# A block of L2's shared expert computed in the routing stage, the experts' stores issued by tile, and L3's gathers issued ahead of the scatters

### What is the reference?

```python
x = x + _L0_ffn_ref(_L0_cond_ref(x, cond_1024, ...), ...)
x = x + _L1_ffn_ref(_L1_cond_ref(cond_1024, x, ...), ...)
x = x + _L2_ffn_ref(_L2_cond_ref(x, cond_1024, ...), ...)
x = x + _L3_ffn_ref(_L3_cond_ref(x, cond_1024, ...), ...)

# _L2_cond_ref: 512 steps
    def step(prev_h, xw):
        next_h = jnp.tanh(prev_h @ Wh + xw)
        return (next_h, next_h)

# _L2_ffn_ref: 7 experts, top 2, a capacity of 732 rows, F = 1024
    h = _layernorm(x, ln_g, ln_b).reshape(Tn, D)
    top_vals, top_idx = jax.lax.top_k(h @ Wr, TOP_K)
    ...
    xe = jnp.zeros((E_ROUTED, CAPACITY, D), h.dtype).at[idx, pos_c].set(h[tok], mode='drop')
    a = jnp.einsum('ecd,edf->ecf', xe, W1)
    b = jnp.einsum('ecd,edf->ecf', xe, W3)
    ye = jnp.einsum('ecf,efd->ecd', jax.nn.silu(a) * b, W2)
    ...
    shared = jax.nn.silu(h @ W1s) * (h @ W3s) @ W2s
    out = routed + SHARED_SCALE * shared

# _L3_ffn_ref: 16 experts, each takes 64 tokens of each of 8 batch rows
    vals, idx = jax.lax.top_k(pv, K)
    tok = x[bidx, idx]
    h = jax.nn.relu(jnp.einsum('bekd,edo->beko', tok, w1) + b1b)
    h = jax.nn.relu(jnp.einsum('bekd,edo->beko', h, w2) + b2b)
    h = jnp.einsum('bekd,edo->beko', h, w3) + b3b
    outputs = jnp.zeros((B, S, O), x.dtype).at[bidx, idx].add(h * vals[..., None])
```

### Which lines change?

Three things. The scan keeps seven of the shared expert's eight blocks; the weights of the shared expert now stay in SBUF through `l2_ffn`, and the routing stage computes the eighth block for all 4096 tokens in eight units of 512 tokens, two units ahead of the ranking matmuls and six behind them. The experts' second set of weight buffers is that of the shared expert, so expert 1's weights are loaded when the eighth block is through. SyncE stores an expert's rows in six transfers, tile by tile, where ScalarE issued one. In `l3_ffn` GpSimd issues the gathers of expert e+3 ahead of the scatters of e-2, where it was the scatters of e and then the gathers of e+3.

```diff
-def layer2_scan(nc, sem, xT, cT, ident, hN, scores, Wx, Wh, bias, h0, Wr, ln_g, ln_b, W1s, W3s, W2s):
+def layer2_scan(nc, sem, xT, cT, ident, hN, scores, Wx, Wh, bias, h0, Wr, ln_g, ln_b,
+                shared_w, FC):
 
     STEPS = 32
     COLS = STEPS * B
     NCH = T // STEPS
     CT = COLS // P
     HALF = COLS // 2
-    E, F = Wr.shape[1], W1s.shape[1]
-    FC = F // P
+    E = Wr.shape[1]
...
-def l2_ffn(nc, sem, xT, ident, hN, scores, out, a):
+def l2_ffn(nc, sem, xT, cT, ident, hN, scores, shared_w, first_f, out, a):
...
+    WIDE = 512
+    WIDES = N // WIDE
+    OWN = FC - first_f
+    UNITS = WIDES * OWN
...
-        w1, w3, w2 = sb("w1", [P, 2, KC, F]), sb("w3", [P, 2, KC, F]), sb("w2", [P, 2, FC, D])
+        w1s, w3s, w2s = (tile for tile, _ in shared_w)
+        w1, w3, w2 = ((sb(n, shape), other) for n, shape, other in (
+            ("w1", [P, KC, F], w1s), ("w3", [P, KC, F], w3s), ("w2", [P, FC, D], w2s)))
...
-                for e in range(2):
-                    load_w13(sp, e)
-                    load_w2(sp, e)
+                load_w13(sp, 0)
+                load_w2(sp, 0)
                 sp.wait_ge(zeroed, 16)
+                sp.wait_ge(ab_pre, UNITS)
+                load_w13(sp, 1)
+                sp.wait_ge(o_pre, WIDES)
+                load_w2(sp, 1)
...
+                def up(u):
+                    c, f = u // OWN, first_f + u % OWN
+                    if u >= 2:
+                        pe.wait_ge(hid_ready, u - 1)
+                    for w, dst in ((w1s, a_ps), (w3s, b_ps)):
+                        for k in range(KC):
+                            last = nc.tensor.matmul(dst[u % 2][:], w[:, k, f * P:(f + 1) * P],
+                                                    cT[:, k, c * WIDE:(c + 1) * WIDE], start=(k == 0), stop=(k == KC - 1))
+                    last.then_inc(ab_pre, 1)
+
+                def down(u):
+                    c, f = u // OWN, first_f + u % OWN
+                    if f == first_f and c:
+                        pe.wait_ge(x_ready, c)
+                    pe.wait_ge(hid_ready, u + 1)
+                    for k in range(KC):
+                        last = nc.tensor.matmul(o_ps[k][:], w2s[:, f, k * P:(k + 1) * P], hid[:, u % 2, :],
+                                                start=(f == first_f), stop=(f == FC - 1))
+                    if f == FC - 1:
+                        last.then_inc(o_pre, 1)
+
                 m = masks.rearrange("p t j e -> p (t j e)")
+                up(0)
+                up(1)
                 pe.wait_ge(masked, 1)
                 nc.tensor.matmul(t_ps[:], same.rearrange("p t b -> p (t b)"), m, start=True, stop=True)
                 nc.tensor.matmul(r_ps[:], lower.rearrange("p t b -> p (t b)"), m, start=True,
                                  stop=True).then_inc(ranked, 1)
                 pe.wait_ge(of_b_ready, 1)
-                nc.tensor.matmul(b_ps[:, 0, :], earlier[:], of_b[:], start=True, stop=True)
-                nc.tensor.matmul(b_ps[:, 1, :], every[:], of_b[:], start=True, stop=True).then_inc(b_pre, 1)
+                pe.wait_ge(tot_read, 1)
+                nc.tensor.matmul(t_ps[:, 0:JE], earlier[:], of_b[:], start=True, stop=True)
+                nc.tensor.matmul(t_ps[:, JE:2 * JE], every[:], of_b[:], start=True, stop=True).then_inc(b_pre, 1)
+                for u in range(2, UNITS):
+                    down(u - 2)
+                    up(u)
+                for u in range(UNITS - 2, UNITS):
+                    down(u)
...
+                for u in range(UNITS):
+                    act.wait_ge(ab_pre, u + 1)
+                    if u:
+                        act.wait_ge(silu_ready, u)
+                    nc.scalar.activation(sig[:], a_ps[u % 2][:], ACT.Sigmoid).then_inc(sig_ready, 1)
...
-                ch.link(nc.vector.tensor_copy(tot[:], t_ps[:].rearrange("p (t r) -> p r t", r=JE)))
+                nc.vector.tensor_copy(tot[:], t_ps[:].rearrange("p (t r) -> p r t", r=JE)).then_inc(tot_read, 1)
+                dve.wait_ge(tot_read, 1)
...
+                def shared(u):
+                    dve.wait_ge(sig_ready, u + 1)
+                    nc.vector.tensor_tensor(silu[:, u % 2, :], a_ps[u % 2][:], sig[:], ALU.mult).then_inc(silu_ready, 1)
+                    dve.wait_ge(silu_ready, u + 1)
+                    if u >= 2 and (u - 2) % OWN == OWN - 1:
+                        dve.wait_ge(o_pre, (u - 2) // OWN + 1)
+                    nc.vector.tensor_tensor(hid[:, u % 2, :], b_ps[u % 2][:], silu[:, u % 2, :],
+                                            ALU.mult).then_inc(hid_ready, 1)
+
+                def add(c):
+                    dve.wait_ge(o_pre, c + 1)
+                    for k in range(KC):
+                        x = xT[:, k, c * WIDE:(c + 1) * WIDE]
+                        last = nc.vector.tensor_tensor(x, o_ps[k][:], x, ALU.add)
+                    last.then_inc(x_ready, 1)
+
+                for u in range(UNITS):
+                    shared(u)
+                    if u >= OWN and u % OWN == min(1, OWN - 1):
+                        add(u // OWN - 1)
+                add(WIDES - 1)
...
+                def store(e):
+                    for r in range(RT):
+                        sp.wait_ge(y_done, e * RT + r + 1)
+                        sp.dma_start(ye[e * CAP + r * RP:e * CAP + (r + 1) * RP, :], y[:, r, :]).then_inc(y_out, 16)
+
                 for e in range(E):
                     if e >= 2:
                         sp.wait_ge(ab_pre, (e - 1) * UP)
@@ -1846,8 +1922,11 @@
                                  ).then_inc(s_rows[e % 2], 16)
                     if e >= 2:
                         load_w13(sp, e)
-                        sp.wait_ge(y_pre, (e - 1) * RT)
+                        store(e - 2)
                         load_w2(sp, e)
+                store(E - 2)
+                store(E - 1)
+                sp.wait_ge(y_out, E * RT * 16)
...
                 act.preload_act_table(ACT.Sigmoid)
-                act.nop().then_inc(y_out, 16)
                 for e in range(E):
                     for f in range(FC):
                         for h in range(2):
                             act.wait_ge(ab_pre, e * UP + (f * 2 + h + 1))
                             nc.scalar.activation(sig[:, h, :], a_ps[h][:], ACT.Sigmoid).then_inc(sig_ready, 1)
 
-                    act.wait_ge(y_out, e * 16 + 16)
+                    if e:
+                        act.wait_ge(y_out, e * (RT * 16))
                     for r in range(RT):
                         act.wait_ge(y_pre, e * RT + (r + 1))
                         nc.scalar.activation(y[:, r, :], y_ps[r % 2][:], ACT.Copy).then_inc(y_done, 1)
-                    act.wait_ge(y_done, e * RT + RT)
-                    act.dma_start(ye[e * CAP:(e + 1) * CAP, :].rearrange("(t p) d -> p t d", p=RP), y[:]
-                                  ).then_inc(y_out, 16)
-                act.wait_ge(y_out, E * 16 + 16)
...
@@ -2244,10 +2319,11 @@
 
                 for e in range(3):
                     gather(e)
-                for e in range(E):
-                    scatter(e)
+                for e in range(E + 2):
                     if e + 3 < E:
                         gather(e + 3)
+                    if e >= 2:
+                        scatter(e - 2)
                 for p in range(2):
                     pool.wait_ge(added[p], E // 2 * MOVED)
...
+            F = a["L2_ffn_W1s"].shape[1]
+            shared_w = [(inner.enter_context(nc.sbuf_tensor(f"shared_{n}", shape, F32)), a[f"L2_ffn_W{n}s"])
+                        for n, shape in (("1", [P, KC, F]), ("3", [P, KC, F]), ("2", [P, F // P, D]))]
             run_stage(nc, layer2_scan, xT, cT, ident, hN, scores, a["L2_cond_Wx"], a["L2_cond_Wh"],
-                      a["L2_cond_b"], a["condT"], a["L2_ffn_Wr"], a["L2_ffn_ln_g"], a["L2_ffn_ln_b"],
-                      a["L2_ffn_W1s"], a["L2_ffn_W3s"], a["L2_ffn_W2s"])
-            run_stage(nc, l2_ffn, xT, ident, hN, scores, out, a)
+                      a["L2_cond_b"], a["condT"], a["L2_ffn_Wr"], a["L2_ffn_ln_g"], a["L2_ffn_ln_b"], shared_w,
+                      7)
+            run_stage(nc, l2_ffn, xT, cT, ident, hN, scores, shared_w, 7, out, a)
         run_stage(nc, lstm_scan, xT, cT, ident, a["L3_cond_Wx"], a["L3_cond_Wh"], a["L3_cond_b"], a["condT"])
```

More of the change, by code:

```diff
@@ L1398, in layer2_scan @@
         g_bc, b_bc, wr = sb("g_bc", [P, D]), sb("b_bc", [P, D]), sb("wr", [P, KC, E])
-        w1, w3, w2 = sb("w1", [P, KC, F]), sb("w3", [P, KC, F]), sb("w2", [P, FC, D])
+        w1, w3, w2 = (tile for tile, _ in shared_w)
         sig, silu, hid = sb("sig", [P, COLS]), sb("silu", [P, 2, COLS]), sb("hid", [P, 2, COLS])
@@ L1438, in _ @@
             sp.dma_start(b_bc[:], ln_b.unsqueeze(0).broadcast_to([P, D])).then_inc(f_loaded, 16)
-            for tile, w in ((w1, W1s), (w3, W3s), (w2, W2s)):
+            for tile, w in shared_w:
                 sp.dma_start(tile[:], chunks(w)).then_inc(f_loaded, 16)
@@ L1670, in l2_ffn @@
```

(29 more changed lines are left out.)

### What does the profiler show before the change?

The page is one execution under the profiler, slowest core; times in us unless marked ns, Lnnn a source line. Parts: engine busy times, 40 slices in busy tenths (PEclk is TensorE's granted clock), DMA queues, the critical chain, the costliest instruction groups (busy, mean ns, idle before and its releaser), DMA issues. The chain is left out here.

```text
span 5546.8 us, 203685 instructions
## 1 busy us (share of the span) xinstructions
PE 4668.2 (84%) x84710; PEld 3945.5 (71%) x84710; DVE 2446.6 (44%) x13761; ACT 1573.8 (28%) x9151; POOL 610.8 (11%) x597
## 2 busy tenths in 40 slices
PE   6775558999999999679999459965999999998655
PEld 5775137888888888568888336654999999997333
DVE  1113864455555555234444313325565565655211
ACT  2222222333333333222222001101444444444111
POOL 0000000121121201300100310013000000000244
PEclk6555565799999999869999779985555555555877
DMA  0000010243343434600000212212000000000333
GB/s 36 2 2 17 0 48 3 91 140 129 135 138 137 142 120 153 214 30 2 2 2 2 106 54 71 68 39 83 4 4 4 4 4 4 4 4 16 83 81 66
DMA packets 136913, 311.54 MB, mean 56 GB/s; under 512 B 17522, under 2 KB 104846, under 8 KB 120420
## 3 DMA queue, kind: packets, MB, share of 16 engines
q0 software_dynamic: 41856, 188.63, 10.7%
q1 hardware_dynamic: 89042, 104.96, 5.9%
q10 hardware_dynamic: 5138, 5.25, 0.3%
HBM read 238.61 MB, written 63.71 MB: 55 GB/s over the span
## 5 line engine op out<-in xcount | busy, mean ns | idle before, releaser
L319 PE MATMUL l_ifg<-l_lo,l_wp 128*128 128x8 f16 x12288 | 569.4, 169 | 3.1 <-DVE l_lo L414 3.0
L319 PE MATMUL l_ifg<-l_hi,l_wp 128*128 128x8 f16 x12288 | 559.9, 169 | 13.5 <-DVE l_hi L409 11.3
L319 PEld LDWEIGHTS l_ifg<-l_hi,l_wp 128*128 128x128 f16 x12288 | 451.1, 105 | 110.8 <-DVE l_hi L409 110.8
L319 PEld LDWEIGHTS l_ifg<-l_lo,l_wp 128*128 128x128 f16 x12288 | 462.4, 105 | 5.1 <-DVE l_lo L414 4.2
L363 ACT ACTIVATE l_s_if<-l_ifg 128x16 f32<-128x16 f32 x1024 | 187.4, 183 | 667.4 <-PE l_ifg L319 605.3
L1018 PE MATMUL l_ps_h<-l_rowsT,l_wbuf 128*128 128x128 f32 x1920 | 343.7, 298 | 24.2 <-issue 16.6
L398 DVE TENSOR_TENSOR l_fc<-l_s_if,l_cell 128x8 f32<-128x8 f32 x1024 | 171.4, 167 | 359.8 <-ACT l_s_if L363 358.3
L298 PE MATMUL l_ifg<-x_T,l_wx 128*128 128x128 f32 x768 | 293.9, 489 | 20.2 <-DVE l_wx L383 20.2
L1028 PE MATMUL l_ps_y<-l_wbuf,l_hid 128*128 128x256 f32 x960 | 298.1, 407 | 4.7 <-DVE l_y L1234 4.7
L1018 PEld LDWEIGHTS l_ps_h<-l_rowsT,l_wbuf 128*128 128x128 f32 x1920 | 271.1, 196 | 35.6 <-issue 20.9
L118 PE MATMUL l_pre<-l_hi,l_wp 128*128 128x8 f16 x4096 | 196.2, 171 | 105.8 <-ACT l_hi L211 105.8
(11 more groups left out here) (411 smaller groups left out, 11166.3 us busy)
## 6 DMA issues: line engine op xcount, KB each, us to landing
l2f_w<-in_L_ffn_W_dram SPq DMA_DIRECT2D x21, 1024.0 KB, 13.8
l_rows<-l_expert_in SPq DMA_DIRECT2D x120, 128.0 KB
l_expert_out<-l_y SPq DMA_DIRECT2D x120, 128.0 KB
l3f_w<-in_L_ffn_w_dram SPq DMA_DIRECT2D x48, 256.0 KB, 3.0
expert_in<-l2r_zeros SPq DMA_DIRECT2D x1, 5124.0 KB, 17.2
l2e_rows<-expert_in SPq DMA_DIRECT2D x7, 732.0 KB
expert_out<-l2e_y ACTq DMA_DIRECT2D x7, 732.0 KB
x_T<-in_xT_dram SPq DMA_DIRECT2D x1, 4096.0 KB, 12.9
```

The lines of the kernel that those rows point to most:

```text
L319: last = nc.tensor.matmul(sums(p, g, m)[:, at:at + B], wp[:, part, k, cols(g, m)], state[j][:, k], start=False, stop=True, skip_group_chec ...
```

### What were the times without the change?

| what | value |
|---|---|
| time, median of 3 runs | 5554.3 us (5542.16 to 5558.44) |
| the profiled execution: time, span | 5548.52 us, 5546.8 us |
| mean granted clock of TensorE | 0.745 of full speed |
| busy share of the span | PE 84%, DVE 44%, ACT 28%, POOL 11% |
| L2 scan, 2700 to 2740 us | PE busy 38.81 of 40 us, granted clock 1.00 |
| L2 scan, tail behind the last step, 3099 to 3108 us | four matmul records of the shared expert (two matmuls) every 0.86 us |
| L2 routing, 3140 to 3220 us | PE busy 0, POOL busy 60.79 of 80 us, granted clock 0.50 |
| L2's 64 scatters | 62.5 us busy, 976 ns each |
| L2 experts, 3300 to 3700 us | PE busy 384.25 of 400 us, granted clock 1.00 |
| load of one matrix of an L2 expert, 1 MB | 13.8 us from issue to landing |
| L3 experts, 5200 to 5300 us | PE busy 63.27 of 100 us, POOL 41.59, granted clock 0.83 |

### What was expected?

It took L3's closed loop of scatters and gathers as the biggest term, with TensorE 97% busy in the L2 scan: 117 (L3) + 29 (scan) + 3 (store) - 4 (moved block) = 145 us off 5554, so 5409 us, range 5375 to 5450.

### Did it help?

The edit saved 3.1% of the run time.

The kernel after takes 5376.3 us (median of 4 runs, 5373.5 to 5391.5), the kernel before 5556.4 us in 4 runs; the ratio is 0.9686 (95% interval 0.966 to 0.9711).

A forecast was written before the change was run, and what follows sets the result against it.

The forecast's parts named there:

- The loop in L3: L3 experts: one chain of scatters, gathers, turning and finishing holds each 22.9 us round; TensorE waits 9.8 us for rows.
- The rival: L3, from a follow-up's forecast: delaying scatters by two experts frees the engines; one place gives 18 us rounds, about 5445 us.
- The new round in L3: L3 experts after the reorder: 14.5 us a round, saving 8.4 us times 14 rounds, 117 us.
- The scan: L2 scan: six matmuls fewer a chunk save 1.7 us in each of 14 chunks, 2.6 us in both tail chunks: 29 us.
- The moved block: Routing: 48 matmuls, 41 us at full clock, mostly run while TensorE idles; 4 us charged for waits and later weights.
- The store: End of the last L2 expert: storing by tiles ends its store about 3 us sooner.

### Why was the prediction right, and where its terms were off?

The main cause of the outcome is the order of GpSimd's transfers in L3. With that order alone, and nothing else changed, the kernel took 5414.0 us instead of 5550.1, ratio 0.9761 (0.9745 to 0.9777): 136 of the 180 us. With only the L2 changes (the moved block and the split store) it took 5507.5 us, 43 us less than before. The prediction said 5409 us, 5375 to 5450; 5376.3 us was measured, 1.3 us inside the lower edge, because two terms were too small. That it fell inside at all is partly luck: the gain in the scan differs from one profiled execution to the next by more than that, 27.4 us in one and none in another.

**The loop in L3: right.** L3's rows are gathered and its results scattered by GpSimd. The prediction read one closed chain: the results of an expert release its scatters, the next gathers stand behind them in program order, their rows hold back a transpose, and behind the transpose stands the matmul that makes the next results. Its mark in the profile of before was that TensorE waited 9.8 us in each round of 22.9 us for gathered rows. With the gathers moved ahead that wait is gone from the trace. The rival, that the delay of the scatters freed the engines, is ruled out: with the gathers just one place earlier and the scatters not delayed, the kernel took 5380.2 us.

**The new round in L3: too long, the term 117 us instead of 136.** The prediction took 14.5 us a round, from TensorE's own 13.1 us and GpSimd's 13.0 us plus something for mutual waits. Measured were 11.57 us for TensorE and 12.83 us for GpSimd. The failed step is that TensorE's 13.1 us were read at a mean granted clock of 0.80 to 0.83, a clock that went up to 1.00 when the waiting went: the eight records of the transposes took 1.97 us in before and 1.04 us in after, and in after it is 1.00 over 120 us. Over the whole stage TensorE was busy 216.9 us before and 186.8 us after for the same matmuls. Mutual waits were few: nine rounds of 11.6 us, then three of 12.8 to 12.9 us in which results waited for earlier scatters to land. So TensorE paces the stage, at 11.7 us an expert from the first result to the last, and GpSimd's longer round shows mostly behind it: with a quarter of the scatters left out the stage took 216.5 us instead of 227.3.

Two smaller errors went the other way. The term was taken 14 times, but TensorE waited for rows in only 13 rounds. And from the last result to the end 24.7 us passed in after, 18.6 us in before, which took 6 us back. From the first result to the last the two traces differ by 142 us (318.2 and 176.0), and 142 less 6 are the 136.

By the Trainium skill, "TensorE: Matmul & The Clock Gate", section "HAM oscillation — how this bites in real kernels", a TensorE whose waits for transfers return in every round falls back to the lower clock each time and pays for it on top of the wait. The trace of before agrees: in the round at 5240 us TensorE stops at 5243 us, and when it starts again at 5252 us the granted clock is 0.50 and is back at 1.00 by 5256 us. Over 120 us the clock was 0.80 with 72.43 us busy before, and 1.00 with 117.62 us busy after.

**The scan: the sum came near, by two errors that cancel, and by luck.** The prediction counted 1.7 us a chunk for 14 chunks and 5.2 us in the tail, 29 us. Up to the start of routing 25.6 us were gained, 5.2 of them in the tail behind the last chunk. At the full clock a chunk lost 2.31 us, not 1.7, since its last step fell by 1.06 us where 0.43 was counted. But the prediction took the full clock for granted: in the profiled execution the clock fell to 1.2 GHz for 3 us or more behind a chunk's light steps, 6 of 13 chunks were longer than 41.7 us, and 12.4 us went back (554.0 us instead of 13 times 41.66). Of the four other profiled executions with the same scan, three had 4, 7 and 8 longer chunks of 13. In the fourth, of the kernel with only the L2 changes, every chunk was longer, 44.4 us against the 44.0 us of the fuller one, and routing began 1.9 us later than before: the scan gained nothing. The fuller scan had no fall in the profile of before and one in 13 chunks with only the order in L3 changed. So falls came more often with the lighter scan, in the few executions that were profiled, but not only with it. What triggers one is open: with the same work spread evenly over the steps the falls stayed, so the run of four light steps is not needed for them.

**The moved block: cheaper than feared.** The eighth block of the shared expert, now computed in the routing stage, was charged 4 us; 0.4 us was measured. All 48 matmuls ran in the time in which TensorE had been idle: the block ended at 3154 us and the scatters were issued until 3195 us, and the experts started as long after routing began as before.

**The store: 13 us, not 3.** An expert's rows are now stored tile by tile and not in one transfer. The step that failed was to guess the length of the last store though it stood in the trace: in before it was issued at 3694.16 us and VectorE began the next stage at 3712.16 us. 732 KB took those 18 us while the DMA engines were 13% busy. With one transfer for the whole expert, but on SyncE, the last store's issue and the next stage's first gather were again 19.1 us apart. So the six parts made the gain: only the last, 122 KB, is left behind the last tile.

The rule behind the 13% is in the Trainium skill, "DMA: Bandwidth & Descriptors", section "Why a DMA increments its semaphore by 16 and not by 1": a transfer uses as many of the 16 engines as the largest number up to 16 that divides the slowest dimension on both sides. Here that is 122, so by the page's rule the estimate is 2 engines, 2/16 = 0.125. The rows agree: 0.13 for this store, in before and with the single store on SyncE.

### What carries over to other kernels?

Follow the chain through one whole round and ask which instruction stands behind which in program order on an engine that only issues transfers: putting the loads one place earlier took a round from 22.9 us to 12.9. When such a wait goes, price the engine's own work at the clock it will have without the wait, from rows at that level, and count the rounds that really have the wait. Where a stage keeps TensorE nearly full, read the granted clock of several executions before a gain of a few us a chunk is booked. For a stage's last transfer, read its time from issue to the next stage's first instruction: what can be sent while the last tiles are still computed comes off it.

### What did the runs show of the hardware that was not expected?

- The granted clock fell to 1.2 GHz in a stretch in which TensorE hardly stops. All waits of TensorE from 2500 to 3000 us in the kernel with only the L2 changes (total us, times, longest us), where every chunk had a fall:

```profile
PE l_ps_pre L118 <- ACT l_hi L1555: 9.4, 34, 0.3
PE l_ps_pre L118 <- DVE l_lo L1612: 5.1, 22, 0.3
```

  No wait is longer than 0.3 us. All waits of TensorE in the same stretch of before, where no chunk had a fall:

```profile
PE l_ps_pre L118 <- DVE l_lo L1612: 5.5, 24, 0.3
PE l_ps_o L1503 <- DVE l_hid L1624: 3.9, 11, 0.4
PE l_ps_pre L118 <- ACT l_hi L1555: 3.0, 11, 0.3
```

  That is 14.5 us of short waits with a fall in every chunk, and 12.4 us with none. The busy share does not tell them apart either. In windows of 44 us TensorE was busy 42.62 us with a fall, and 42.61 us with none in another window of the new scan. In the old scan it was busy 42.81 us both with none and with one. The Trainium skill, "TensorE: Matmul & The Clock Gate", section "A second HAM failure mode: psum-queue depth-cycling", tells of a kernel in which short idle times between groups of matmuls make the clock go back and forth. The picture is alike here, but no run shows that the short waits cause the falls.
- A store whose slowest dimension is 122 moved 45 to 47 GB/s at a DMA share of 0.13: 732 KB in 18 us.
